# Score tiles of two heads with 64 queries each, and early halves 64 key columns narrower

## The edit

A score tile u held one head with 128 queries. Now tile u of a step holds two heads with 64 queries each: tiles 0 and 1 the early 64 queries (side 0) of heads 0, 1 and of heads 2, 3, tiles 2 and 3 the late 64 queries (side 1). On side 0 the last 64 key columns are after every query, and the products, the maximum, the exponent and both scaled parts leave them out, but for the first 8 and the last 4 steps, which stay whole. The queries of a step are turned by two transfers of 64 partitions each, one for each side, in place of one of 128 partitions. Weighing reads the same columns of the turned probabilities in another order of access; where its diagonal block was done whole in one product, there are now two. The high and low parts of the rotated queries lie in another order, so that they pair up by tile, and the mask is loaded as a 64x64 block, twice.

```diff
@@ -114,9 +114,34 @@
     return z % FSLOTS, z, (u - GROUPS[z][0]) * 256 * (where(u // 4)[1] + 1)
 
 
-def score_cuts(i):
-
-    off, w = (128 if i == 4 else 0), 128 * (i + 1)
+def whole(n):
+
+    return n < 2 * NG or n + 2 * AHEAD >= N
+
+
+def side(u):
+
+    return u % 4 // 2
+
+
+def blocks_wide(u):
+
+    return 128 * (where(u // 4)[1] + 1)
+
+
+def columns(u):
+
+    return blocks_wide(u) - (64 if side(u) == 0 and not whole(u // 4) else 0)
+
+
+def mask_end(u):
+
+    return 1088 if side(u) == 0 and whole(u // 4) else 1024
+
+
+def score_cuts(u):
+
+    off, w = (128 if where(u // 4)[1] == 4 else 0), columns(u)
     cut = min(512 - off, w)
     return off, [(0, cut)] + ([(cut, w)] if w > cut else [])
 
...
@@ -217,7 +242,7 @@
         self.P = own("P", [128, 4, 1024])
         self.F = own("F", [128, FSLOTS, 2048], F16)
         self.FT = own("FT", [128, RING * 1024], F16)
-        self.Q = own("Q", [128, 2, 12, 128], F16)
+        self.Q = own("Q", [128, 2, 2, 768], F16)
         self.QS = own("QS", [128, 2, 1536], F16)
         self.R1 = own("R1", [128, 4, 64])
...
@@ -377,7 +403,25 @@
 
 def rotated_parts(m, n):
 
-    return m.QS[:, n % 2, 1024:1536].rearrange("p (h a d) -> p h a d", h=2, a=4)
+
+    flat = m.QS[:, n % 2, 1024:1536]
+    hi = bass.AP(flat.tensor, flat.offset, [flat.ap[0], [320, 2], [128, 2], [1, 64]])
+    lo = bass.AP(flat.tensor, flat.offset + 64, [flat.ap[0], [192, 2], [128, 2], [1, 64]])
+    return hi, lo
+
+
+def query_weights(m, n, h):
+
+
+    a, g = divmod(h, 2)
+    Q = m.Q[:, n % 2, a, :]
+    return [Q[:, 256 * x + 128 * g:256 * x + 128 * g + 128] for x in range(3)]
+
+
+def by_sides(turned):
+
+
+    return turned.rearrange("p (a g) (h q) -> p a g h q", a=2, h=2)
 
 
...
         b, i, g = where(n)
-        off, cuts = score_cuts(i)
-        base = key_slot(b, 0) * 128
-        Q, K = m.Q[:, n % 2, :, :], m.K
-        e.wait_ge(s.q_in[n % 2], 16 * (n // 2 + 1))
+        off, cuts = score_cuts(4 * n + 2 * p)
+        base, K = key_slot(b, 0) * 128, m.K
+        e.wait_ge(s.q_in[p][n % 2], 16 * (n // 2 + 1))
         e.wait_ge(s.k_in, 16 * (n // NG + 1))
         for h in (2 * p, 2 * p + 1):
             u = 4 * n + h
+            qh, ql, qp = query_weights(m, n, h)
             e.wait_ge(s.mk, u - 1)
             for lo, hi in cuts:
                 o, keys = m.pS[u % 2][:, off + lo:off + hi], slice(base + lo, base + hi)
-                e.eng.matmul(o, Q[:, h, :], K[:, AHI, keys], start=True, stop=False)
-                e.eng.matmul(o, Q[:, h, :], K[:, ALO, keys], start=False, stop=False)
-                e.eng.matmul(o, Q[:, 4 + h, :], K[:, AHI, keys], start=False, stop=False)
-                e.eng.matmul(o, Q[:, 8 + h, :], K[:, BHI, keys], start=False, stop=False)
+                e.eng.matmul(o, qh, K[:, AHI, keys], start=True, stop=False)
+                e.eng.matmul(o, qh, K[:, ALO, keys], start=False, stop=False)
+                e.eng.matmul(o, ql, K[:, AHI, keys], start=False, stop=False)
+                e.eng.matmul(o, qp, K[:, BHI, keys], start=False, stop=False)
                 if not halved(n, p):
-                    op = e.eng.matmul(o, Q[:, 8 + h, :], K[:, BLO, keys], start=False, stop=True)
+                    op = e.eng.matmul(o, qp, K[:, BLO, keys], start=False, stop=True)
             if not halved(n, p):
                 op.then_inc(s.s, 1)
         if halved(n, p):
             for lo, hi in cuts:
                 for h, top in ((2 * p, 0), (2 * p + 1, 64)):
                     o, keys = m.pS[h % 2][:, off + lo:off + hi], slice(base + lo, base + hi)
-                    op = e.eng.matmul(o, Q[top:top + 64, 8 + h, :], K[top:top + 64, BLO, keys], start=False, stop=True)
+                    qp = query_weights(m, n, h)[2]
+                    op = e.eng.matmul(o, qp[top:top + 64], K[top:top + 64, BLO, keys], start=False, stop=True)
                     if hi == cuts[-1][1]:
                         op.then_inc(s.s, 1)
 
...
@@ -682,11 +727,11 @@
         b, i, g = where(n)
         ft = turned_at(m, n, 0, 1024 * (i + 1)).rearrange("p (h c q) -> p h c q", h=4, q=128)
         V = m.V[:, key_slot(b, j), :, :]
-        o = m.pY[n % 2].rearrange("p (h q) -> p h q", h=4)[:, :, lo:hi]
-        return o, V[:, 0, :], V[:, 1, :], ft[:, :, j, lo:hi], ft[:, :, i + 1 + j, lo:hi]
+        o = m.pY[n % 2].rearrange("p (h a q) -> p a h q", h=4, a=2)[:, lo // 2:hi // 2]
+        return o, V[:, 0, :], V[:, 1, :], by_sides(ft[:, lo:hi, j, :]), by_sides(ft[:, lo:hi, i + 1 + j, :])
 
     def weigh(n, j, start=False, stop=False):
-        o, vh, vl, hi, lo = weighed(n, j, 0, 128)
+        o, vh, vl, hi, lo = weighed(n, j, 0, 4)
         if start:
             weigh_ready(n)
         e.eng.matmul(o, vh, hi, start=start, stop=False)
...
@@ -782,10 +822,10 @@
             if q == 2 and second:
                 queries.up_half(n + 2 * AHEAD)
                 diagonal_half(n, False, not first and done == 0)
-                op = diagonal_rest(n, False, first and done == k)
                 if not first:
-                    op = diagonal_whole(n, done == k)
-                op.then_inc(s.pv, 1)
+                    diagonal_half(n, True)
+                    diagonal_rest(n, True)
+                diagonal_rest(n, False, done == k).then_inc(s.pv, 1)
             for j in quarter(n, q):
                 done += 1
                 weigh(n, j, not first and j == 0, done == k and (q >= 2 or not second))
...
@@ -1434,15 +1475,14 @@
 def vector_attention(e, m, s, tiles, queries):
     def maximum(u):
 
-        i = where(u // 4)[1]
-        w = 128 * (i + 1)
-        off, _ = score_cuts(i)
+        w, end = columns(u), mask_end(u)
+        off, _ = score_cuts(u)
         e.wait_ge(s.s, u + 1)
         if u >= 4:
             e.wait_ge(s.fl, u - 3)
         if u >= 8:
             e.wait_ge(s.ex, u - 7)
-        e.eng.tensor_tensor_reduce(out=m.P[:, u % 4, 0:w], in0=m.pS[u % 2][:, off:off + w], in1=m.mask[:, 1024 - w:1024],
+        e.eng.tensor_tensor_reduce(out=m.P[:, u % 4, 0:w], in0=m.pS[u % 2][:, off:off + w], in1=m.mask[:, end - w:end],
                                    scale=m.neg[:, :], scalar=3.0e38, op0=ALU.add, op1=ALU.min,
                                    accum_out=m.nm[:, u % 8:u % 8 + 1]).then_inc(s.mk, 1)
 
...
@@ -1453,10 +1493,10 @@
         e.eng.reciprocal(m.rc[:, u % 8:u % 8 + 1], m.sn[:, u % 8:u % 8 + 1]).then_inc(s.rc, 1)
 
     def scaled_lo(u):
-        w = 128 * (where(u // 4)[1] + 1)
+        w, lo = columns(u), blocks_wide(u)
         slot, _, at = parts_place(u)
         e.wait_ge(s.fh, u + 1)
-        e.eng.scalar_tensor_tensor(out=m.F[:, slot, at + w:at + 2 * w], in0=m.P[:, u % 4, 0:w],
+        e.eng.scalar_tensor_tensor(out=m.F[:, slot, at + lo:at + lo + w], in0=m.P[:, u % 4, 0:w],
                                    scalar=m.rc[:, u % 8:u % 8 + 1], in1=m.F[:, slot, at:at + w],
                                    op0=ALU.mult, op1=ALU.subtract).then_inc(s.fl, 1)
 
...
@@ -1786,7 +1827,9 @@
         e.wait_ge(s.pl, n + 1)
         if n >= 2:
             e.wait_ge(s.s, 4 * (n - 1))
-        e.eng.dma_start_transpose(out=m.Q[:, n % 2, :, :], in_=m.QS[:, n % 2, :]).then_inc(s.q_in[n % 2], 16)
+        for a in range(2):
+            e.eng.dma_start_transpose(out=m.Q[:, n % 2, a, :].rearrange("p (c q) -> p c q", q=64),
+                                      in_=m.QS[64 * a:64 * a + 64, n % 2, :]).then_inc(s.q_in[a][n % 2], 16)
 
     def turn_probabilities(u):
 
...
```

More of the change, by code:

```diff
@@ L194, in own @@
             return t
-        self.mask = own("mask", [128, 1024])
+        self.mask = own("mask", [128, 1088])
         self.rope = own("rope", [128, NT, 2, 64])
@@ L334, in __init__ @@
         self.upe, self.up, self.ropeq, self.ropea = sem("upe"), sem("up"), sem("ropeq"), sem("ropea")
-        self.qh, self.ql, self.ph, self.pl, self.q_in = sem("qh"), sem("ql"), sem("ph"), sem("pl"), sems("q_in", 2)
+        self.qh, self.ql, self.ph, self.pl = sem("qh"), sem("ql"), sem("ph"), sem("pl")
+        self.q_in = [sems("q_first", 2), sems("q_second", 2)]
         self.s, self.mk, self.ex, self.sm, self.rc, self.fh, self.fl = (
@@ L616, in score @@
         u = 4 * n + h
-        off, cuts = score_cuts(i)
+        off, cuts = score_cuts(u)
         base = key_slot(b, 0) * 128
-        Q = m.Q[:, n % 2, :, :]
-        e.wait_ge(s.q_in[n % 2], 16 * (n // 2 + 1))
+        qh, ql, qp = query_weights(m, n, h)
+        e.wait_ge(s.q_in[h // 2][n % 2], 16 * (n // 2 + 1))
         e.wait_ge(s.k_in, 16 * (n // NG + 1))
@@ L627, in score @@
             o, keys = m.pS[u % 2][:, off + lo:off + hi], slice(base + lo, base + hi)
[L628 to L632, removed]
+            e.eng.matmul(o, qh, m.K[:, AHI, keys], start=True, stop=False)
+            e.eng.matmul(o, qh, m.K[:, ALO, keys], start=False, stop=False)
+            e.eng.matmul(o, ql, m.K[:, AHI, keys], start=False, stop=False)
+            e.eng.matmul(o, qp, m.K[:, BHI, keys], start=False, stop=False)
```

(40 more changed lines are left out.)

## What the kernel has to compute

```python
c_Q = rms_norm(x @ Wq_down, q_norm_w)
q_nop = (c_Q @ Wq_up).reshape(B, T, N_HEAD, NOPE_DIM)
q_pe = (c_Q @ Wq_pe).reshape(B, T, N_HEAD, ROPE_DIM)
...
scores = jnp.einsum('bhqd,bhkd->bhqk', q, k) * SCALE
mask = jnp.tril(jnp.ones((T, T), dtype=bool))
scores = jnp.where(mask[None, None], scores, jnp.finfo(scores.dtype).min)
attn = jax.nn.softmax(scores, axis=-1)
y = jnp.einsum('bhqk,bhkd->bhqd', attn, v)
...
return y @ Wo
...
return jnp.einsum('bsd,od->bso', x_q, w_rram)
...
x = x + _L0_attn_ref(xn, ...) + _L0_ffn_ref(xn, ...)
```

## Where the time went without the edit

| | |
|---|---|
| time, median of 3 runs | 1711.99 us (1711.47 to 1712.14) |
| span of the profiled execution | 1708.6 us |
| PE busy | 1660.4 us, 97% |
| DVE busy | 1328.9 us, 78% |
| ACT busy | 1129.5 us, 66% |
| POOL busy | 589.4 us, 34% |
| DMA queue q1 (all transposes are in it) | 77.3% of 16 engines' span |
| chain that ended last | PE 82%, issue 5%, DVE 5%, ACT 3%, DMA 3% |

### One profiled run, no edit

How to read it: one execution, slowest core, us unless ns; L and a number is a source line. 1 busy time by engine, 2 the same in 40 slices (tenths; PEclk the granted TensorE clock), 3 DMA queues, 4 the chain that set the end, 5 groups by cost and what they waited for, 6 DMA issues and landing times.

```text
span 1708.6 us, 30083 instructions
## 1 busy us (share of the span) xinstructions
PE 1660.4 (97%) x9579; PEld 843.8 (49%) x9579; DVE 1328.9 (78%) x3369; ACT 1129.5 (66%) x2464; POOL 589.4 (34%) x1047
## 2 busy tenths in 40 slices
PE   4789999999999999999999999999999999999999
PEld 3545455544544445555454445555454444554444
DVE  5888878768788788778868787876878878877775
ACT  5777767567676666667766666756767666666663
POOL 2323334333333333433323333433333333343320
PEclk9899999999999999999999999999999999999999
DMA  9368888879878889996869977887887988988886
GB/s 258 96 106 143 150 147 146 147 129 158 159 141 161 137 152 155 165 156 122 158 124 162 177 145 150 145 150 131 156 160 142 163 142 145 160 154 145 143 154 128
DMA packets 910775, 254.57 MB, mean 149 GB/s; under 512 B 897368, under 2 KB 899930, under 8 KB 910298
## 3 DMA queue, kind: packets, MB, share of 16 engines
q1 hardware_dynamic: 899920, 228.99, 77.3%
q10 hardware_dynamic: 9162, 17.37, 3.5%
q0 software_dynamic: 1536, 6.29, 1.1%
HBM read 19.79 MB, written 8.39 MB: 16 GB/s over the span
## 4 chain that ended last, share of the span: by engine, by line
PE 82%; issue 5%; DVE 5%; ACT 3%; DMA 3%; POOL 1%; SPq 0%; DVEq 0%; ACTq 0%; POOLq 0%
PE bank L648 6%; PE bank L650 6%; PE bank L649 6%; PE bank L651 6%; PE bank L753 6%; PE bank L755 6%; PE bank L754 6%; PE bank L692 5%; PE bank L693 5%; PE bank L694 5%; PE bank L660 4%; DVE F L1459 2%; PE bank L420 2%; PE bank L421 2%; PE bank L456 1%
## 5 line engine op out<-in xcount | busy, mean ns | idle before, releaser
L1041 ACT ACTIVATE P<-P,nm 128x512 f32<-128x512 f32 (+7 forms) x512 | 394.4, 771 | 443.2 <-DVE nm L1445 443.0
L1445 DVE CUSTOM_DVE_ANT_0 P<-bank,mask,neg 128x512 f32<-128x512 f32 (+7 forms) x512 | 399.0, 815 | 260.1 <-PE bank L660 251.1
L1679 POOL TENSOR_SCALAR sn<-sm 128x1 f32<-128x1 f32 x512 | 204.2, 399 | 930.8 <-ACT P L1041 920.5
L1036 ACT ACTIVATE F<-P,rc 128x512 f16<-128x512 f32 (+7 forms) x512 | 378.5, 767 | 79.9 <-DVE rc L1453 59.5
L1459 DVE SCALAR_TENSOR_TENSOR F<-P,rc,F 128x512 f16<-128x512 f32 (+7 forms) x512 | 416.3, 825 | 2.8 <-ACT F L1036 2.4
L648 PE MATMUL bank<-K,Q 128*128 128x512 f16 (+3 forms) x760 | 248.5, 327 | 0.1
L650 PE MATMUL bank<-K,Q 128*128 128x512 f16 (+3 forms) x760 | 248.5, 327 | 0.0
L649 PE MATMUL bank<-K,Q 128*128 128x512 f16 (+3 forms) x760 | 248.5, 327 | 0.0
L651 PE MATMUL bank<-K,Q 128*128 128x512 f16 (+3 forms) x760 | 248.5, 327 | 0.0
L753 PE MATMUL bank<-WO,YH 128*128 128x512 f16 x512 | 194.3, 379 | 3.4 <-DVE YL L1465 3.1
L754 PE MATMUL bank<-WO,YH 128*128 128x512 f16 x512 | 194.0, 379 | 0.0
(11 more groups left out here) (230 smaller groups left out, 2879.4 us busy)
## 6 DMA issues: line engine op xcount, KB each, us to landing
out<-X ACTq DMA_DIRECT2D x31, 256.0 KB, 3.8
X<-in_x ACTq DMA_DIRECT2D x28, 256.0 KB, 3.6
FT<-F SPq DMA_TRANSPOSE x348, 4.3
wo<-in_Wo POOLq DMA_DIRECT2D x4, 1024.0 KB, 7.0
V<-CC SPq DMA_DIRECT2D x32, 64.0 KB, 2.8
Q<-QS SPq DMA_TRANSPOSE x128, 4.1
X<-in_x SPq DMA_DIRECT2D x4, 256.0 KB, 8.8
kv<-in_Wkv_up POOLq DMA_DIRECT2D x1, 1024.0 KB, 12.6
```

Source lines behind the costliest of these rows:

```text
L1036: return e.eng.activation(dst, src, ACT.Copy, scale=scale)
L1041: e.eng.activation(m.P[:, u % 4, 0:w], m.P[:, u % 4, 0:w], ACT.Exp, bias=m.nm[:, u % 8:u % 8 + 1], scale=-1.0, accum_out=m.sm[:, u % 8:u % ...
L1445: e.eng.tensor_tensor_reduce(out=m.P[:, u % 4, 0:w], in0=m.pS[u % 2][:, off:off + w], in1=m.mask[:, 1024 - w:1024], scale=m.neg[:, :], sca ...
```

## Forecast, written ahead of the run

The prediction took TensorE to bound the kernel in the steady stages. Saving 27.7 us of its columns, less some 2 us for added waits, it forecast 1686 us, range 1680 to 1708 us.

## Measured

The edit hardly moved the run time (-0.46%).

The changed kernel takes 1701.72 us (median of 4 runs, 1701.22 to 1706.18) against 1711.73 us before (median of 4): a ratio of 0.9954, 95% interval 0.994 to 0.9968. It is 10 us faster, where 26 us were forecast. The profiled span is 1700.3 us, 8.3 us less than before.

A forecast was written before the change was run, and what follows sets the result against it.

The forecast's parts named there:

- That TensorE bounds the kernel, and that only its columns count: Steady stages: TensorE busy 198 to 200 of 200 us, so only columns taken from it move the end.
- 27.7 us: TensorE's score products: 4.5 x 64 columns at 0.414 ns save 119 ns a tile, 27.7 us over 232 tiles.
- That 128 more issues fit into SyncE's queue: SyncE's queue: waiting for inputs about 890 us of the span, it takes 128 more issues with little delay for probabilities.
- The 2 us set against the gain: Turned queries and probabilities: some 2 us of added waits where they arrive later.
- The way to the other side: Queries' transfers: packets double, q1 goes from 77.3% to some 94%, probabilities arrive late, about 1735 us; slower had chance 0.15.

The follow-up runs named there:

- the kernel with 17.2 us of waits for turned inputs: The changed kernel with the late queries' transfer issued behind the two transposes of probabilities of the same half step: 1719.09 us, ratio 1.0049 to the kernel before.

## Afterwards

### Why the prediction was right about the columns and wrong about the second transfer

The main cause of the small gain: the change saves some 22 us on TensorE's path and gives about 13 us of it back through 128 more issues in SyncE's queue. Most of the time that these hold the queue is hidden, but now and then they stand between probabilities that are ready and their transfer: TensorE's waits for turned probabilities rose from 0.7 us (one wait) to 15.4 us (17 waits). With one transfer for the queries and the narrower tiles kept (its scores are those of wrong queries, with the same amount of work), the kernel took 1688.5 us in place of 1701.7 us; with a small extra transfer, a twelfth of the size of one of the two, ahead of that one, it took 1701.3 us.

- **That TensorE bounds the kernel, and that only its columns count: right.** Its busy time fell by 26.6 us, where 27.7 us were forecast. With one transfer for the queries, the kernel took 1688.5 us against 1710.0 us for the kernel before beside it, so 21.5 us reached the end. TensorE's idle time grew by some 5 us there (53.0 us against 48.2), of which waits for the probabilities are about 3 us; the rest has no single wait that explains it.
- **That 128 more issues fit into SyncE's queue, since it waits for 890 us of the span: wrong, and this is the step that failed.** A queue that waits half of the time can still be late. It issues one transfer after the other, and its work comes in bursts: around 450 us the probabilities were ready at 450.3 us and issued at 457.3 us, behind transfers of the next tile and two of the queries. The mean time from ready to issued rose from 1.15 to 1.67 us, and fell to 1.28 us with one transfer. The 890 us weren't all free either: 297 us of them stand at the line that issues the probabilities, mostly inside the recorded durations of its issues. By those durations, the queue was in use for 61% of the span and is now for 72%.
- **The 2 us set against the gain for turned queries and probabilities that arrive later: mis-sized.** The second transfer cost 13.2 us. With all columns computed, so at TensorE's old pace, it cost 11.0 us (1721.0 against 1710.0 us), so it isn't TensorE's higher speed that makes it felt. The gain of 21.5 us less 13.2 us gives 8.3 us, where 10.0 us were measured; the difference is that of the kernel before in the two sets of runs (1711.7 and 1710.0 us).
- **The way to the other side, that two transfers make twice as many packets and fill the DMA engines: it didn't happen.** Queue q1 had 904,032 packets against 899,920, and its share rose by 3 points, not 17. The small extra transfer gave the same loss as the change with no more time of the DMA engines (1319 us with and without it). So the forecast had looked for the danger in the transfers, while it was in their issue.
- **The time forecast, 1686 us, and its range, 1680 to 1708 us.** The measured 1701.7 us lies inside the range, but by its width and not by the working: 26 us of gain were forecast and 10 us came. The kernel with one transfer came within 3 us of 1686 us, partly because the kernel before was 2 us faster in that set of runs; its gain was 21.5 us.

The Trainium skill's page "DMA: Bandwidth & Descriptors", section "Rules for kernel authors", advises against splitting a transfer over two halves of the partitions and for one of 128 partitions, because both halves use the same 16 engines. The runs agree with the advice (the split cost 13.2 us), but here a small extra transfer that left the engines' time unchanged cost as much, so the price was in the issuing queue. The same page, section "Anatomy of one DMA — SWDGE (gpsimd) path", says of the DMA engines that they don't wait on semaphores, and that such a wait happens on the issuing sequencer before dispatch. The trace agrees: the waits for the probabilities' low parts stand in SyncE's own queue, 383.0 us with one transfer for the queries and 226.8 us with two.

### What to carry to other kernels

Price a DMA transpose also by what it holds of its issuing queue: here 1.4 to 1.7 us for each one added, even at a twelfth of the bytes, so a split nearly doubles that. Look at what stands behind it in the queue and when that was ready, not at the queue's mean idle share. And moving an issue behind the critical transfer puts it behind that transfer's wait too: the idle time ahead of it is lost, and what follows pays. With the second transfer of queries moved in this way, the kernel took 1719.1 us in place of 1701.7 us.

### What the runs showed of the hardware

- A transpose of 64 partitions by 128 columns held SyncE's queue for 1.34 us in the median and landed after 2.5 us; one of 64 partitions by 1536 columns, twelve times larger, held it for 1.49 us and landed after 3.6 us. One of 128 partitions by 1536 columns held it for 1.65 us and landed after 4.1 us.
- The price of more issues isn't linear: one small extra transfer in each step cost 12.9 us over the kernel with one transfer for the queries, the second 42.6 us more, though each added the same 1.7 us to the time that the queue was held.
- A wait of 2.35 us of TensorE was followed by 5 us at a granted clock of 0.66. In the kernel with 17.2 us of waits for turned inputs, the longest 4.1 us, TensorE was idle 6.8 us more than in the changed kernel, and the same products took 8.1 us longer at a mean granted clock of 0.991 in place of 0.997, so the waits went with a loss of more than their own length.
